# Four constant products of a step moved from before the slot scores to before the ranks, and nine a step in the last steps

### Which function is being tuned?

```python
# attention: LN is layernorm, h = LN(x)
Wh = h @ W
e = leaky((Wh @ a1)[:, None] + (Wh @ a2)[None, :], 0.2)
e = where(adj > 0, e, -9e15)
x = x + elu(softmax(e, axis=1) @ Wh)
# experts: one of 32 for each token
xf = LN(x)
idx = argmax(xf @ router_w.T + router_b, axis=-1)
hid = relu(einsum('nd,ndh->nh', xf, W1[idx]) + b1[idx])
x = x + relu(einsum('nh,nhd->nd', hid, W2[idx]) + b2[idx])
```

### What does the change do?

The group of four constant products moves behind the first small products of the tail (`tail_ends`), in front of the ranks, and now stands in every attending step (u up to 63). The group at the end of a step has nine products as before while `do.ahead` holds (u up to 58), and five in the steps 59 to 62, which had none.

```diff
@@ the step of TensorE @@
                     keep_busy(u, par, 2)
                 if do.search:
                     fold(u + LAG, par, 0)
-                if do.ahead:
-                    keep_busy(u, par, 4)
                 if do.attend:
                     tail_scores(u, par)
                 if do.search:
                     fold(u + LAG, par, 1)
                 if do.prepare:
                     tail_ends(u + 2)
+                if do.attend:
+                    keep_busy(u, par, 4)
                 if do.place:
                     ranks(u - 2)
                 if do.post:
@@
                     tail_slots(u + 2, par)
                 if do.post:
                     logits(u - 1)
-                if do.ahead:
-                    keep_busy(u + 1, 1 - par, 9)
+                if do.fetch:
+                    keep_busy(u + 1, 1 - par, 9 if do.ahead else 5)
                 if isinstance(u, int) and u == NS:
                     flag_counts()
```

### What did one profiled run look like?

One profiled execution on the slowest core, in us unless ns is written; L12 is line 12 of the kernel. 1 busy time (PEld: TensorE's weight loads), 2 busy tenths in 40 slices (PEclk: granted clock), 3 DMA queues, 4 the chain that ended last, 5 costly groups with the idle time before them and its releaser, 6 DMA issues.

```text
span 1060.3 us, 25495 instructions
## 1 busy us (share of the span) xinstructions
PE 885.5 (84%) x4456; PEld 609.8 (58%) x4524; DVE 758.0 (71%) x4010; ACT 786.9 (74%) x1339; POOL 683.2 (64%) x766
## 2 busy tenths in 40 slices
PE   5989488898989988898988898898898957388994
PEld 4767255565655655565655565555565646266773
DVE  5878267787778877787877787777787864455663
ACT  2656678898979988988988988898898811166663
POOL 3778366666767766766766766677676764156664
PEclk9999689988989998989998989899999976599998
DMA  9998979999999999999999999999999993155551
GB/s 344 396 381 285 367 270 410 401 374 411 394 415 398 416 388 405 397 382 413 408 397 409 396 398 413 399 392 413 415 385 412 296 241 103 42 162 164 169 168 48
DMA packets 84778, 357.32 MB, mean 337 GB/s; under 512 B 26070, under 2 KB 52655, under 8 KB 68353
## 3 DMA queue, kind: packets, MB, share of 16 engines
q1 hardware_dynamic: 56226, 296.78, 72.8%
q0 software_dynamic: 27776, 60.06, 15.8%
q10 hardware_dynamic: 736, 0.05, 0.0%
HBM read 343.67 MB, written 32.05 MB: 354 GB/s over the span
## 4 chain that ended last, share of the span: by engine, by line
PE 30%; DMA 27%; issue 19%; POOL 14%; DVE 8%; POOLq 1%; ACT 0%; DVEq 0%; ACTq 0%
DMA G_all<-wh_table,idx 23%; POOL G_all L614 12%; PE psO L1661 8%; PE psW L1577 6%; PE psO L1798 3%; PE psF L1595 2%; PE psO L1586 2%; DMA out_x<-raw_all,tok 1%; PE psL L1787 1%; PE psO L1663 1%; PE psW L1787 1%; DMA wh_table<-mean_sb 1%; PE psO L1568 1%; POOL out_x L690 1%; PE psT L1671 1%
## 5 line engine op out<-in xcount | busy, mean ns | idle before, releaser
L614 POOL DMA_INDIRECT G_all<-wh_table,idx x384 | 411.2, 1071 | 224.7 <-issue 128.7
L737 ACT ACTIVATE sg<-raw_all,minus_tiny 128x1024 fp8e4<-128x1024 int32 x256 | 311.5, 1217 | 3.5 <-DMA raw_all<-in_adj 3.1
L740 ACT ACTIVATE sg<-raw_all,minus_half 128x1024 fp8e4<-128x1024 int32 x256 | 313.5, 1225 | 0.0
L1661 PE MATMUL psO<-G_all,diag 128*128 128x256 f32 x640 | 190.5, 455 | 16.2 <-DVE diag L1161 16.2
L1586 PE MATMUL psO<-word_no,share 128*128 128x512 bf16 x826 | 199.0, 381 | 3.1
L1661 PEld LDWEIGHTS psO<-G_all,diag 128*128 128x128 f32 x640 | 140.9, 229 | 42.0 <-issue 19.3
L1586 PEld LDWEIGHTS psO<-word_no,share 128*128 128x128 bf16 x885 | 87.7, 104 | 90.9 <-issue 1.1
L1595 PE MATMUL psF<-sg,fold_w 128*128 128x512 bf16 x512 | 135.6, 388 | 0.0
L900 DVE MAX8 top_word<-psF 128x8 f32<-128x256 f32 x256 | 108.1, 425 | 12.9 <-issue 10.7
L690 POOL DMA_INDIRECT out_x<-raw_all,tok x81 | 78.9, 974 | 59.5 <-DVE raw_all L1517 30.7
L644 POOL DMA_INDIRECT regions<-x,posu x64 | 67.8, 1059 | 42.1 <-issue 24.3
(11 more groups left out here) (224 smaller groups left out, 1890.9 us busy)
## 6 DMA issues: line engine op xcount, KB each, us to landing
raw_all<-in_adj SPq DMA_DIRECT2D x128, 2048.0 KB
raw_all<-regions SPq DMA_DIRECT2D x84, 130.0 KB, 2.1
wh_table<-G_all POOLq DMA_DIRECT2D x16, 520.0 KB, 9.2
x_sb<-in_x SPq DMA_DIRECT2D x8, 1024.0 KB, 16.9
G_all<-wh_table,idx POOLq DMA_INDIRECT x384
regions<-pad_row SPq DMA_DIRECT2D x32, 130.0 KB
x_sb<-in_L_ffn_W SPq DMA_DIRECT2D x4, 512.0 KB
x_sb<-in_L_ffn_W SPq DMA_DIRECT2D x8, 256.0 KB
```

Source lines behind the costliest of these rows:

```text
L614: pool.indirect_dma_start(out=G[par][:, k, :], out_offset=None, in_=table[:, :], in_offset=bass.IndirectOffsetOnAxis(ap=idx[par][:, k:k + ...
L737: act.activation(sign_of[par][q][0], raw_of[b][q % 2][0], ACT.Identity, bias=minus_tiny[:, 0:1], scale=TINY, saturate=False)
L740: act.activation(sign_of[par][q][1], raw_of[b][q % 2][1], ACT.Sign, bias=minus_half[:, 0:1], saturate=False).then_inc(a_sg, 1)
L1661: pe.matmul(psO[par][:, 0:D], diag[:, k, :], G[par][:, k, 0:D], start=(k == 0), stop=False)
```

### What were the times without the change?

| | before |
|---|---|
| median of 3 runs | 1067.19 us (1064.69 to 1069.18) |
| the profiled execution | 1062.02 us, span 1060.3 us |
| busy share PE, DVE, ACT, POOL | 84%, 71%, 74%, 64% |
| chain that ended last | PE 30%, DMA 27%, issue 19%, POOL 14%, DVE 8% |
| 300 to 450 us | PE busy 134.44 us, granted clock 0.93, DMA share 1.00, 402 GB/s |
| 825 to 850 us | PE busy 22.42 us, granted clock 1.00, DMA share 1.06, 271 GB/s |
| 850 to 875 us | PE busy 15.50 us, granted clock 0.68 |
| 875 to 900 us | PE busy 20.03 us, granted clock 0.64 |

### Faster or slower?

Run time went down by 0.63%.

| | before | after | ratio, 95% interval |
|---|---|---|---|
| median of 16 runs each | 1066.3 us | 1060.17 us | 0.9937 (0.9917 to 0.9958) |
| again, beside the experiments | 1069.79 us | 1063.45 us | 0.9950 (0.9924 to 0.9976) |

The change makes the kernel faster by 6 us. An execution counts as slow when it is over 1.5% above the fastest of its kernel, as the first profiled one of the changed kernel is (1067.64 us), so the lines of "after" come from a second one, of 1059.94 us.

What follows compares the result with a forecast made beforehand. The loop was taken as a ring of waits between gathers, VectorE and TensorE, with DMA always busy. Loop about zero (-5 to +6 us) and about 7 us gained in the last five steps gave 1060 us, range 1051 to 1069.

Steps and rivals of the forecast that it cites:

- The last five steps, 7 to 9 us, from weighted sums at full clock: Steps 61 to 63 each save about 2.5 us at full clock, steps 59 and 60 perhaps 1.5 us more.
- fit into the idle time: Last steps: nine added products, 1.95 us, fit idle before slot_s (1.45 us) and before the ranks (about 1 us).
- A longer idle stretch costs clock.: TensorE in the loop: after 1.26 us idle, the ten products of a weighted sum took 4.04 us against 2.40 us.
- the moved products fill waits ahead of the ranks: Late-gather loop steps: moved products fill waits for VectorE ahead of the ranks and the weighted sum; no size given.
- As DMA stays full, I put the loop at about zero.: In the loop the DMA engines stay busy, so the change gives about zero, -5 to +6 us.
- Four products leave the path ahead of the scores, up to 0.87 us.: Loop steps with early gathers: the slot scores come up to 0.87 us sooner.
- Ten more loop steps at low clock, the strongest way to no gain.: Longer idle drops the clock in about ten more loop steps, 1.6 us each; nine products fail at the end; about 1073 us.

### Why was the prediction right in its time and wrong in its reasons?

The forecast of 1060 us was met by 1060.17 us, but by luck: it gave 7 us to the last five attending steps and about nothing to the loop before them, and it was the other way round. The main cause of the measured gain is TensorE's clock in the loop. Four constant products behind the slot scores, in front of the ranks, let the weighted sum run at full clock in steps whose gathers come late; the sum's end releases the next gathers. With the move in the loop alone the kernel took 0.9925 of the time before (0.9896 to 0.9954), and long weighted sums (over 3.5 us) fell from 15 to 6 of 53 steps in its trace. With four products more in front of the ranks and none taken away it took 0.9886 (0.9843 to 0.9930); with the four taken away and put nowhere 1.0008 (0.9977 to 1.0039).

*The last five steps, 7 to 9 us, from weighted sums at full clock.* Wrong. With the products of these steps alone the time was 1.0011 of before (0.9976 to 1.0046), so they give at most 2.6 us. The step that failed was that each sum is worth about 2.5 us there, with the clock held by nine products that "fit into the idle time". In the trace of the whole change TensorE still idled 3.65 and 5.49 us in front of the slot scores in two of these steps, and their weighted sums took 4.61 us. And a weighted sum that did run in 2.40 us brought nothing, since the next step waited for gathers that the end of an earlier, half-clock sum had released; GpSimd issued them about 1.3 us apart, and the last took 7.11 us to land. Standing on the chain of waits in one trace was taken for a saving of the whole; the next wait was close behind.

*"A longer idle stretch costs clock."* This is the step that hid the loop's gain. It came from one pair of rows, 1.26 us of idle and then 4.04 us for the ten products, and took the idle stretch alone for the cause. TensorE's idle time in front of the scores did grow, from 20.5 to 46.8 us between 300 and 750 us, but what runs between that idle and the weighted sum decided how the sum ran. Before, the weighted sum was long in 14 of 20 steps with late gathers; with the whole change in 2 of 30 (in 7 of 24 in another execution, of 1067.64 us); with the four products left out in 19 of 25. In one late step of the changed kernel the clock fell after 3.26 us of idle, the granted clock was 0.50 while the four products ran, and the weighted sum behind them took 2.40 us, its time at full clock. The Trainium skill, TensorE: Matmul & The Clock Gate, section "Part 1: The HAM clock gate", says that "the default state is throttled, and activity releases the throttle". The trace of that step agrees.

The prediction did say that the moved products fill waits ahead of the ranks, but gave this no price. They are not free: with the whole change the slot scores started 0.50 us sooner in the mean of 53 steps, and the weighted sum 0.48 us later behind them. The net saving up to the sum's end, 0.45 us a step, is about the 0.44 us by which the sum itself became shorter. No run delayed the ranks without adding products behind the scores, so what that delay does by itself stays open.

*"As DMA stays full, I put the loop at about zero."* Right in part. Of those 0.45 us a step, 0.39 us returned in the same traces as a longer time from the sum's end to the next slot_s (4.60 us against 4.21 us), in which gathers are issued and land. But not all returned: with the move in the loop alone the kernel was 8.0 us faster by its ratio (4.9 to 11.1). The DMA share was 1.00 before and 0.99 after from 190 to 840 us, and the mean rate of 399 GB/s before was no ceiling, as single slices of its page reach 416. A DMA share near 1.00 did not show that DMA set the whole time; the waits showed more, with GpSimd's 25.1 us behind the weighted sum before and 5.4 us after.

*Four products leave the path ahead of the scores, up to 0.87 us.* Right as a mechanism: VectorE's wait for the scores fell from 9.9 to 0.4 us. By itself it showed no gain, since the kernel with the four left out had most of this relief (3.0 us) and no gain. That kernel also lost clock (0.890 against 0.907), so an effect of the earlier scores that the clock's loss cancelled stays open; no run held the clock and moved the scores alone.

*Ten more loop steps at low clock, the strongest way to no gain.* The reverse happened: 9 fewer long sums with the move alone, 13 fewer with the whole change (8 fewer in its other execution). The forecast's own working, ten steps at 1.6 us, makes 16 us and not the 6 us that lead to its 1073 us; it didn't say where the rest would go.

### What carries over to other kernels?

Filler work that keeps TensorE's clock up is worth most right in front of the products whose end releases other engines, if what it delays there is less than what the clock gives back: in the late steps here the sum began 0.42 us later behind the scores and took 1.14 us less. The same filler ahead of a wait of uncertain length is spent before the idle stretch comes. Before moving it, count over all steps how often the critical product ran at half clock and what ran just before it, rather than read one pair. When a wait gets shorter, look for the one that grows in its place. A predicted time that comes out right is no proof of its terms: time the parts of the change separately.

### What did the runs show of the hardware that was not expected?

More work made the kernel faster: 19 constant products a step where there had been 15, 0.9886 of the time (0.9843 to 0.9930), as the loop's granted clock rose from 0.94 to 0.97 in the traces. And the place of the same 15 products changed the clock: the median granted share of the timed runs was 0.911 with four in front of the scores and 0.924 with these four in front of the ranks.
